# Attention stage written out, and queries projected as two full blocks

**Trace summary.** The page is one execution under the profiler, slowest core; times in us unless marked ns, Lnnn a source line. Parts: engine busy times, 40 slices in busy tenths (PEclk is TensorE's granted clock), DMA queues, the critical chain, the costliest instruction groups (busy, mean ns, idle before and its releaser), DMA issues. The chain is left out here.

```text
span 2243.1 us, 50486 instructions
## 1 busy us (share of the span) xinstructions
PE 2105.7 (94%) x16776; PEld 1790.2 (80%) x16776; DVE 1390.8 (62%) x2852; ACT 1117.9 (50%) x2216; POOL 960.3 (43%) x1062
## 2 busy tenths in 40 slices
PE   6999978999999999999897899999989999999997
PEld 5999976666666666665797899999978888888886
DVE  5888854567666666677563677778864445444442
ACT  5666643455555555555455333333434445445442
POOL 0000001235454545554473444444426665655653
PEclk9999987999999999999899899999999999999999
DMA  6666630212222222212697444454434544455442
GB/s 232 239 239 239 239 120 26 104 52 84 78 68 72 73 71 74 80 60 76 232 315 229 141 149 146 146 177 145 141 104 95 116 90 111 94 111 114 89 87 30
DMA packets 127221, 285.23 MB, mean 127 GB/s; under 512 B 20705, under 2 KB 58338, under 8 KB 120674
## 3 DMA queue, kind: packets, MB, share of 16 engines
q1 hardware_dynamic: 77026, 173.04, 23.0%
q0 software_dynamic: 50048, 110.14, 19.2%
HBM read 187.17 MB, written 95.42 MB: 126 GB/s over the span
## 5 line engine op out<-in xcount | busy, mean ns | idle before, releaser
L1044 DVE TENSOR_REDUCE neg_max<-ring 128x2 f32<-128x512 f32 (+1 forms) x384 | 250.9, 680 | 105.0 <-PE ring L1555 105.0
L815 POOL TENSOR_SCALAR_AFFINE_SELECT weights_diag<-weights_diag 128x512 f32<-128x512 f32 x256 | 155.7, 633 | 333.9 <-ACT weights_diag L927 333.8
L2749 POOL DMA_INDIRECT out<-eo,row_put x128 | 201.2, 1572 | 162.9 <-ACT eo L2813 138.4
L2887 DVE TENSOR_TENSOR ex_hid<-ex_up_ps,gelu 128x512 f32<-128x512 f32 x128 | 86.9, 688 | 172.3 <-ACT gelu L2797 169.9
L2797 ACT ACTIVATE gelu<-ex_gate_ps 128x512 f32<-128x512 f32 x128 | 76.2, 595 | 187.6 <-PE ex_up_ps L62 184.6
L2219 POOL DMA_INDIRECT picked_rows<-results,lo_row_now x128 | 133.8, 1045 | 55.8 <-issue 29.3
L927 ACT ACTIVATE weights_diag<-ring 128x512 f32<-128x512 f32 x256 | 138.6, 602 | 27.6 <-PE ring L1571 25.7
L60 PE MATMUL ex_down_ps<-ex_dn_lo,ex_hid_hi 128*128 128x256 f32 x512 | 145.0, 283 | 2.8 <-issue 2.8
L312 POOL DMA_DIRECT2D c<-c_sb x31 | 17.0, 549 | 302.3 <-DVE c_sb L378 302.3
L61 PE MATMUL ex_down_ps<-ex_dn_hi,ex_hid_lo 128*128 128x256 f32 x512 | 145.4, 284 | 0.0
L62 PE MATMUL ex_down_ps<-ex_dn_hi,ex_hid_hi 128*128 128x256 f32 x512 | 144.9, 283 | 0.0
(11 more groups left out here) (392 smaller groups left out, 7697.9 us busy)
## 6 DMA issues: line engine op xcount, KB each, us to landing
ug_raw<-in_w_ug SPq DMA_DIRECT2D x32, 1028.0 KB, 4.9
dn_raw<-in_w_dn SPq DMA_DIRECT2D x32, 640.0 KB
q_t<-sorted_rows SPq DMA_DIRECT2D x136, 128.0 KB
moe_w<-in_expert_gu SPq DMA_DIRECT2D x16, 1024.0 KB
results<-c0n POOLq DMA_DIRECT2D x33, 256.0 KB
x_raw<-in_x_t SPq DMA_DIRECT2D x32, 256.0 KB, 5.0
c0n<-c SPq DMA_DIRECT2D x32, 256.0 KB, 3.9
c0r<-c SPq DMA_DIRECT2D x32, 256.0 KB
```

Source lines behind the costliest of these rows:

```text
L815: nc.gpsimd.affine_select(part, part, [[0, G], [1, P]], ALU.is_ge, 0.0, base=0, channel_multiplier=-1).then_inc(kept_done, 1)
L1044: nc.vector.tensor_reduce(out, src, AX_X, ALU.max, negate=True).then_inc(max_done, 1)
L2749: nc.gpsimd.indirect_dma_start(out=out_rows, out_offset=bass.IndirectOffsetOnAxis(ap=at, axis=0), in_=eo[c][:, n, :], in_offset=None, comp ...
L2887: nc.vector.tensor_tensor(hid[f % 2][:], up_ps[f % 2][:], gelu[f % 2][:], ALU.mult).then_inc(hid_done, 1)
```

**Old kernel.**

| | before |
|---|---|
| median of 3 runs | 2225.65 us (2222.24 to 2234.14) |
| the profiled execution's own time | 2244.71 us |
| its span | 2243.1 us |
| TensorE (PE) busy | 2105.7 us, 94% |
| VectorE (DVE) busy | 1390.8 us, 62% |
| ScalarE (ACT) busy | 1117.9 us, 50% |
| GpSimd (POOL) busy | 960.3 us, 43% |
| 700 to 800 us, in the attention stage | PE 95.8, DVE 69.2, ACT 55.3, POOL 52.9 us busy, granted PE clock 1.00 |
| an issue of the shift's transfer on the queue of SyncE | 64 of them, median 537 ns |
| from issue to landing, the load of 256 KB at line 704 | 2.6 us at least, 3.9 median, 7.8 at most |
| VectorE's copy of queries (line 1088) | 0.68 us |

**Reference program.**

```python
def _gqa(x, wq, wk, wv, wo):
    B, S, C = x.shape
    n_rep = N_HEADS // N_KV_HEADS
    q = (x @ wq.T).reshape(B, S, N_HEADS, HEAD_DIM)
    k = (x @ wk.T).reshape(B, S, N_KV_HEADS, HEAD_DIM)
    v = (x @ wv.T).reshape(B, S, N_KV_HEADS, HEAD_DIM)
    k = jnp.repeat(k, n_rep, axis=2)
    v = jnp.repeat(v, n_rep, axis=2)
    scale = 1.0 / np.sqrt(HEAD_DIM).astype(np.float32)
    attn = jnp.einsum('bqhd,bkhd->bhqk', q, k) * scale
    causal = jnp.tril(jnp.ones((S, S), dtype=bool))
    attn = jnp.where(causal, attn, jnp.float32(-jnp.inf))
    attn = jax.nn.softmax(attn, axis=-1)
    out = jnp.einsum('bhqk,bkhd->bqhd', attn, v).reshape(B, S, C)
    return out @ wo.T
...
h = x + _gqa(_rmsnorm(x, attn_norm_w), wq, wk, wv, wo)
out = h + _moe(_rmsnorm(h, ffn_norm_w), gate_w, expert_w)
```

**Patch.** The loop over batches 8 to 27 is gone: all batches are written out on each of the five engines, and semaphore values are constants.

Queries are projected as two blocks of 128 full rows. A group's 32 rows hold an even head in rows 0 to 15 and the next, odd one in rows 16 to 31. ScalarE copies both blocks in one instruction to the even places of `q_t` (before, ScalarE and VectorE copied two blocks each), and SyncE then issues four transfers a batch, one for each group, from rows 16 to 31 of the even places to rows 0 to 15 of the odd ones. The shift's row is now row 16. Scores contract over 16 rows and turned scores over 17, where both had 32. The first scores of a batch wait for the four transfers. The rows with a one for the keys are loaded and not set on the chip. Two tiles, `t_more_hi` and `t_more_lo`, stand in for the part of the query weights' tiles that is no longer there when the next stage uses them again.

```diff
--- before.py
+++ after.py
...
+HALF = 2 * HD
+QB = G // 2
...
+        self.one_rows = sb("one_rows", [P, 1])
...
-        self.wqk_raw = sb("wqk_raw", [P, KT, G + 1, P])
-        self.wqk_hi = sb("wqk_hi", [P, KT, G + 1, P], F32R)
-        self.wqk_lo = sb("wqk_lo", [P, KT, G + 1, P], F32R)
+        self.wqk_raw = sb("wqk_raw", [P, KT, QB + 1, P])
+        self.wqk_hi = sb("wqk_hi", [P, KT, QB + 1, P], F32R)
+        self.wqk_lo = sb("wqk_lo", [P, KT, QB + 1, P], F32R)
...
-        t_hi, t_lo = ([first[:].rearrange("p k (c s) -> p c k s", c=2), *(rest[:, n, 0:2 * KT, :].rearrange("p (c k) s -> p c k s", c=2) for n in range(KT))]
-                      for first, rest in ((nt_hi, at.wqk_hi), (nt_lo, at.wqk_lo)))
+        t_hi, t_lo = ([first[:].rearrange("p k (c s) -> p c k s", c=2), rest[:].rearrange("p k c s -> p (k c s)")[:, 0:2 * KT * P].rearrange("p (c k s) -> p c k s", c=2, k=KT),
+                       more[:]] for first, rest, more in ((nt_hi, at.wqk_hi, t_more_hi), (nt_lo, at.wqk_lo, t_more_lo)))
...
-        A_ORDER = (("out_proj", -2, B), ("values_q1", -1, B), ("heads_q0", -1, B), ("heads_q1", -1, B), ("q_a", 2, B), ("q_b", 2, B), ("values_q0", 0, B))
+        A_ORDER = (("out_proj", -2, B), ("values_q1", -1, B), ("heads_q0", -1, B), ("heads_q1", -1, B), ("q", 2, B), ("values_q0", 0, B))
...
-        def over_batches(engine, body):
-            for n in range(FIRST, STEADY[0]):
-                body((0, n))
-            with engine.Fori(0, (STEADY[1] - STEADY[0]) // 4) as j:
-                for n in range(4):
-                    body((j, STEADY[0] + n))
-            for n in range(STEADY[1], LAST + 1):
+        def over_batches(body):
+            for n in range(FIRST, LAST + 1):
                 body((0, n))
...
-                sp.dma_start(q_t[b[1] % 4][0:P:32, :, q * P:(q + 1) * P], shift[q][:]).then_inc(shift_in[q], 16)
+                sp.dma_start(q_t[b[1] % 4][HD:P:32, :, q * P:(q + 1) * P], shift[q][:]).then_inc(shift_in[q], 16)
+
+            def move_odd_heads(i):
+                n = (i[1] + 2) % 4
+                sp.wait_ge(a_free, per_a("q", i) + 1)
+                for g in range(NKV):
+                    sp.dma_start(q_t[n][32 * g:32 * g + HD, 1:G:2, :], q_t[n][32 * g + HD:32 * g + HALF, 0:G:2, :]).then_inc(odd_heads_in, 16)
...
-            over_batches(sp, body)
+                if exists(later(i, 2)):
+                    move_odd_heads(i)
+
+            over_batches(body)
...
             def keep_q(i):
-                act.wait_ge(queries_done, times(2, i, 6))
-                nc.scalar.activation(q_t[(i[1] + 2) % 4][:, 2:4, :], piece_a[:].rearrange("p (j s) -> p j s", j=2), ACT.Copy).then_inc(a_free, 1)
+                act.wait_ge(queries_done, times(1, i, 3))
+                nc.scalar.activation(q_t[(i[1] + 2) % 4][:, 0:G:2, :], piece_a[:].rearrange("p (j s) -> p j s", j=2), ACT.Copy).then_inc(a_free, 1)
 
...
-            def keep_q(i):
-                dve.wait_ge(queries_done, times(2, i, 5))
-                nc.vector.tensor_copy(q_t[(i[1] + 2) % 4][:, 0:2, :], piece_a[:].rearrange("p (j s) -> p j s", j=2)).then_inc(a_free, 1)
...
-                if has_next:
-                    keep_q(i)
...
                     ring_free(times(12, i, 12), times(12, i, 2))
                     until(pe, b_free, per_b("kv", later(i, -1)) + 1)
+                    pe.wait_ge(odd_heads_in, times(16 * NKV, i, 2 * 16 * NKV))
                 elif r == 1:
                     ring_free(times(12, i, 16), times(12, i, 6))
-                    until(pe, a_free, per_a("q_b", later(i, -1)) + 1)
...
-                        rows = slice(32 * g, 32 * g + 32)
+                        rows = slice(32 * g, 32 * g + HD)
                         nc.tensor.matmul(slot(2 * r + 1, g)[:, c * keys:(c + 1) * keys], q_t[n][rows, j, q * P:(q + 1) * P], k_t[n][rows, 0:keys],
...
-                    rows = slice(32 * g, 32 * g + 32)
+                    rows = slice(32 * g, 32 * g + HD + 1)
                     nc.tensor.matmul(slot(2 * r, g)[:], k_t[n][rows, k * P:(k + 1) * P], q_t[n][rows, :, q * P:(q + 1) * P],
...
-            def queries(i, name, heads_):
-                take_a(name, i)
-                for c, j in enumerate(heads_):
-                    for k in range(KT):
-                        last = exact_product(nc, piece_a[:, c * S:(c + 1) * S], (at.wqk_hi[:, k, j, :], at.wqk_lo[:, k, j, :]),
-                                             (nt_hi[:, k, :], nt_lo[:, k, :]), k == 0, k == KT - 1)
-                last.then_inc(queries_done, 1)
+            def queries(i, c):
+                if c == 0:
+                    take_a("q", i)
+                for k in range(KT):
+                    last = exact_product(nc, piece_a[:, c * S:(c + 1) * S], (at.wqk_hi[:, k, c, :], at.wqk_lo[:, k, c, :]),
+                                         (nt_hi[:, k, :], nt_lo[:, k, :]), k == 0, k == KT - 1)
+                if c == QB - 1:
+                    last.then_inc(queries_done, 1)
...
-                    queries(i, "q_a", (0, 1))
+                    queries(i, 0)
...
-                    queries(i, "q_b", (2, 3))
+                    queries(i, 1)
...
-    q_rows = np.zeros((G, NKV, 32, D), np.float32)
-    q_rows[:, :, 1:HD + 1] = a[F0 + "wq"].reshape(NKV, G, HD, D).swapaxes(0, 1)
-    k_rows = np.zeros((1, NKV, 32, D), np.float32)
-    k_rows[0, :, 1:HD + 1] = a[F0 + "wk"].reshape(NKV, HD, D)
+    q_rows = a[F0 + "wq"].reshape(NKV, QB, HALF, D).swapaxes(0, 1)
+    k_rows = np.zeros((1, NKV, HALF, D), np.float32)
+    k_rows[0, :, 0:HD] = a[F0 + "wk"].reshape(NKV, HD, D)
...
-        "w_qk": by_rows(np.concatenate([q_rows, k_rows], 0).reshape(-1, D)).reshape(P, KT, G + 1, P),
+        "w_qk": by_rows(np.concatenate([q_rows, k_rows], 0).reshape(-1, D)).reshape(P, KT, QB + 1, P),
+        "one_rows": (np.arange(P) % HALF == HD).astype(np.float32).reshape(P, 1),
```

More of the change, by code:

```diff
@@ L67 @@
 VW = NKV * HD
+HALF = 2 * HD
+QB = G // 2
 class AttentionConstants:
-    LOADS = 14
+    LOADS = 15
     HIGHS = 5 + 4 * KT
@@ L107, in __init__, with cond_ffn_phase @@
         self.w_lo_done = sem("at_w_lo_done")
-def cond_ffn_phase(nc, sem, x_t, w_ug, w_dn, cond, c0, at, norm_w, w_qk, w_v, w_o, ident_in, mask_in, route_consts):
+def cond_ffn_phase(nc, sem, x_t, w_ug, w_dn, cond, c0, at, norm_w, w_qk, one_rows, w_v, w_o, ident_in, mask_in, route_consts):
     UG = 2 * KT * H0
@@ L179, in _ @@
             load_x(0, 1)
-            for dst, src in ((at.wqk_raw, w_qk), (at.wv_raw, w_v), (at.wo_raw, w_o), (at.norm, norm_w), (at.ident, ident_in), (at.mask, mask_in),
+            for dst, src in ((at.wqk_raw, w_qk), (at.one_rows, one_rows), (at.wv_raw, w_v), (at.wo_raw, w_o), (at.norm, norm_w), (at.ident, ident_in), (at.mask, mask_in),
                              *zip((at.norm2, at.gate_raw, at.earlier_raw, at.iota, at.region, at.rules, at.tile_index, at.own_row), route_consts)):
@@ L280, in attention_weights @@
                 for t in range(KT):
-                    nc.scalar.activation(at.wqk_hi[:, t, 0:G], at.wqk_raw[:, t, 0:G], ACT.Copy, scale=at.norm_q[:, t:t + 1]).then_inc(at.w_hi_done, 1)
-                    nc.scalar.activation(at.wqk_hi[:, t, G], at.wqk_raw[:, t, G], ACT.Copy, scale=at.norm[:, t:t + 1]).then_inc(at.w_hi_done, 1)
+                    nc.scalar.activation(at.wqk_hi[:, t, 0:QB], at.wqk_raw[:, t, 0:QB], ACT.Copy, scale=at.norm_q[:, t:t + 1]).then_inc(at.w_hi_done, 1)
+                    nc.scalar.activation(at.wqk_hi[:, t, QB], at.wqk_raw[:, t, QB], ACT.Copy, scale=at.norm[:, t:t + 1]).then_inc(at.w_hi_done, 1)
                     nc.scalar.activation(at.wv[:, t, 0:VW], at.wv_raw[:, t], ACT.Copy, scale=at.norm[:, t:t + 1]).then_inc(at.w_hi_done, 1)
@@ L382, in attention_weights @@
                 for t in range(KT):
-                    for lo, raw, norm, hi in ((at.wqk_lo[:, t, 0:G], at.wqk_raw[:, t, 0:G], at.norm_q, at.wqk_hi[:, t, 0:G]),
-                                              (at.wqk_lo[:, t, G], at.wqk_raw[:, t, G], at.norm, at.wqk_hi[:, t, G]),
+                    for lo, raw, norm, hi in ((at.wqk_lo[:, t, 0:QB], at.wqk_raw[:, t, 0:QB], at.norm_q, at.wqk_hi[:, t, 0:QB]),
+                                              (at.wqk_lo[:, t, QB], at.wqk_raw[:, t, QB], at.norm, at.wqk_hi[:, t, QB]),
                                               (at.wv[:, t, VW:2 * VW], at.wv_raw[:, t], at.norm, at.wv[:, t, 0:VW]),
@@ L459 @@
 SLOTS = 6
-STEADY = (8, 28)
 EM = 8
@@ L483, in attention_phase @@
         minus_half = sb("at_minus_half", [P, 2 * TT])
-        one_rows = sb("one_rows", [P, 1])
         zeros = sb("zeros", [P, D])
@@ L552, in attention_phase @@
         free_row = sb("free_row", [P, EM], U32)
+        t_more_hi = sb("t_more_hi", [P, 2, KT, P], F32R)
+        t_more_lo = sb("t_more_lo", [P, 2, KT, P], F32R)
         ring = [bank(f"ring{n}") for n in range(SLOTS)]
@@ L585, in attention_phase @@
         kv_done = sem("kv_done")
+        odd_heads_in = sem("odd_heads_in")
         max_t_done = sem("max_t_done")
```

(19 more changed lines are left out.)

**Predicted.** The prediction took TensorE to set the attention stage's pace, so work taken off it should show almost in full. From 2225.65 us it took 38 for queries and 14 for the loop, added 4 for transfers: 2177 us, range 2152 to 2204.

**Outcome.** Change in run time: -0.46%.

The changed kernel took 2216.9 us in the median of 10 runs (2212.44 to 2219.84), the kernel before 2224.64 us beside it. The medians are 7.7 us apart. The ratio of the runs is 0.9954 with a 95% interval of 0.994 to 0.9968, which is about 10 us off. Forecast were 48 us off and a time between 2152 and 2204 us.

What follows compares the result with a forecast made beforehand.

Steps and rivals of the forecast that it cites:

- the sum itself: Whole kernel: 2225.65 - 38 - 14 + 4 = 2177.7, rounded to 2177 us, with everything after attention staying as it is.
- Twelve fewer query matmuls: Attention stage, TensorE: 0.123 us each, 1.47 us a batch, 47 us over 32 batches; 80% taken, 38 us saved.
- The loop: Attention batches 8 to 27: 22.3 us each in the loop, 21.4 written out; up to 18 us saved, 14 taken.
- The four transfers: Query moves before each batch's first scores: they just fit or delay TensorE by some tenths, 4 us lost in all.
- the shift's own transfer isn't delayed: SyncE's queue in attention: the shift's move is issued ahead of the four new transfers, so no delay to it.
- The way to the other side: Attention: transfers land 3 us late every batch, VectorE waits eat the query saving; 96 us lost, 52 gained, 2265; slower 0.04.

**Why the prediction was wrong.**

The direction was right and the size wrong: 48 us were forecast and 10 came, 0.46%, which is inside the 0.5% either way that had been given a chance of 0.04. The main cause is that the change also contracts the score products over 16 and 17 rows where they had 32. That shortens no matmul by the traces (8 of the turned scores take 1.14 us with either), and with it TensorE's granted clock falls to half at short idle times that left it at full with 32 rows. With all 32 rows put back and all else of the change kept, the kernel took 2190.3 us against 2216.9: 27 us lost to the contraction.

Point by point:

- The step that failed is the sum itself: it takes every matmul that stays to cost what it did, at a clock of 1.00. The smaller contraction was listed among the changes and given no term, and what it cost is 27 us. Measured, the body of the stage ran at 0.96 and the two stretches of 40 us at its start at 0.70 and 0.83 (1.00, 0.90 and 0.91 in the kernel before). A wait of 0.42 us for the router's logits, in every second pass, set off a fall eight times in twelve, and each made its pass 1.7 to 3.2 us longer. The kernel before had seven waits of 1.4 to 1.6 us in this stretch of its two traces at a clock of 1.00, and one of 1.86 us at which it fell. For the waits of 0.4 us two conditions are needed: with the waits removed and the small contraction kept, the clock from 440 to 1000 us was 1.00 and the time 2193.7 us; with the waits kept and 32 rows, 1.00 and 2190.3 us.
- The wait has a cause of its own. Each half of the queries has six matmuls less, 0.7 us, and the half ahead of the wait no longer covers VectorE, which is held 1.93 us in a product of 4 elements a row that takes 0.15 us elsewhere. The product takes 1.96 us in the kernel before written out too, and TensorE doesn't wait there. The Trainium skill, "SBUF — State Buffer", section "🔬 SBUF: two separate sides", says that an operation of VectorE with two inputs in SBUF and one of GpSimd that reads SBUF exclude each other for a whole instruction. The trace agrees in that the product ended with GpSimd's addition in the same 0.1 us, and that it took 0.15 us when moved to another place. What held it at first the trace leaves open: its record starts at 514.00 us and the addition's at 514.61, while GpSimd was issuing an indirect transfer.
- Twelve fewer query matmuls were to give 1.47 us a batch, and 80% of it, 38 us in all. The size was nearly right where the clock held: 25 passes took 534.7 us written out with the old queries and 506.3 with the new ones at 32 rows, 1.14 us a pass, 36 us over 32. Of the missing 0.3 us a pass the waits for the logits explain the most: with them removed too a pass is 20.03 us and not 20.25. In the total, 26.8 us came through (2217.1 against 2190.3), since the stage's start didn't get shorter: its third load is issued at 436.8 us against 434.0.
- The loop was to give 14 us. Written out alone the kernel took 2217.1 us against 2228.2, 11 us less, 8.4 of it in the 20 passes by a second trace of before, about 2 of them by a fall of the clock in that trace. The first trace of before overstated the loop (445.7 us for 20 passes, 435.9 in the second); it was of an execution 20 us over the median, which the table of before shows.
- The four transfers were to cost 4 us and were the way in which the kernel might have got slower. They land in 2.0 us in the median, and in the changed kernel TensorE waited for them once, 4.9 us at the stage's start. In the body of the stage they cost nothing. That the shift's own transfer isn't delayed missed in one place: at the stage's start four of them stand ahead of a shift in SyncE's queue, 2.59 us together, and TensorE's wait for that shift is 7.4 us in the changed kernel with 32 rows, where it is 4.6 in the kernel before written out.
- The way to the other side was to add 96 us and take off 52. From 2225.65 that makes 2270 us and not the 2265 that were given.

By the ratios to the kernel before, each uncertain by some 0.2 to 0.3%, the loop takes off 0.48%, the queries with their transfers 1.25%, and the contraction puts 1.27% back, which leaves the measured 0.46%.

What stays open: whether the two conditions would be enough in the body with all query matmuls in place (the kernel with 17 rows in the old layout has no such waits there), why the first trace of before was long, the exact share of either product in the falls, and why four of the twelve waits brought no fall. With 32 rows in the turned scores alone it was every fourth of twelve equal waits that brought one, so something besides length and rows decides. That the falls in the body begin at a wait is read from the traces; a wait of a known length wasn't varied.

**What to carry to other kernels.**

Cutting the rows of a contraction from 32 to 16 or 17 saved TensorE no time here, as the columns stayed, and it cost the clock: try zero rows where they are free, and look at the granted clock of the stage, not of the kernel. When work is taken off a full engine, ask which waits it was covering; here moving one tiny operation up in VectorE's list was worth 23 us. Compare a profiled execution's own time with the median before reading a cost of a few tenths of a microsecond a pass from it.

**What the runs showed of the hardware.**

- With contractions of 16 and 17 rows the granted clock fell to its lower level at an idle time of 0.42 us of TensorE, eight times in twelve; with 32 rows it held at each of the same twelve.
- Longer idle times with 32 rows, in the two traces of the kernel before: the clock held at seven of 1.4 to 1.6 us and fell at one of 1.86.
- With 32 rows in the turned scores and 16 in the others, twelve equal waits of 0.42 us brought three falls, at every fourth of them, 163.9 us apart.
- The fall outlives its cause: in the changed kernel one begins at about 517.5 us, at a wait of 0.41 us, and the clock is back at 1.00 from 524.5 us on.
- A VectorE product of 128x4 elements took 1.93 us beside a GpSimd operation and 0.15 us away from it.
- A turn of a loop on five engines cost about 1.5 us in the pass that holds the branch, in a wait of TensorE for VectorE, and nothing in the other three.
